# Two store semaphores for two ring buffers, and one chunk's statistics one mix slot later

## The edit

The stores out of x chunks 14 and 15 get a semaphore each, so that the load of z2 chunk 5 waits for the two stores of x chunk 14 alone, and that of chunk 6 for those of x chunk 15. Before, both loads waited for all four stores. The four quarters of chunk 5's statistics go from behind slots 10 to 13 to behind slots 11 to 14, counted from 0. The root and the factors of chunk 5 move by one slot with them.

```diff
-        st_S, st_A, st_Z, st_B = (sem(f"x1_stored_from_{w}") for w in "SAZB")
+        st_A, st_Z, st_B = (sem(f"x1_stored_from_{w}") for w in "AZB")
+        st_S = [sem(f"x1_stored_from_S{s}") for s in range(len(X_S))]
...
-        MIX_STATS = {GN_STATS + 1: 13, GN_STATS + 2: 20, GN_STATS + 3: MIXSLOTS - 5}
+        MIX_STATS = {GN_STATS + 1: 14, GN_STATS + 2: 20, GN_STATS + 3: MIXSLOTS - 5}
...
                     elif isinstance(before, tuple):
-                        sp.wait_ge(st_S, 32 * len(X_S))
+                        sp.wait_ge(st_S[X_S.index(before[1])], 32)
...
                     if part == 1:
-                        stored = st_S if k in X_S else st_A if k in X_A else st_Z if k in X_Z else st_B
+                        stored = st_S[X_S.index(k)] if k in X_S else st_A if k in X_A else st_Z if k in X_Z else st_B
```

## What the kernel has to compute

```python
x = x + _L0_conv_ref(_gn(x), fc_w, fc_b)    # group norm; 4x4 windows shifted, mixed by a 16x16 matrix
x = x + _L1_conv_ref(_gn(x), z2, z3, ...)   # group norm; triangle layer, below

def _L1_conv_ref(z1, z2, z3, ...):          # 256 x 256 pixels of 64 channels
    a, b_, c = _ln(z1), _ln(z2), _ln(z3)    # layer norm over channels
    z12 = _lin(a, l1) * sigmoid(_lin(a, g1))
    z13 = _lin(a, l2) * sigmoid(_lin(a, g2))
    p2 = _lin(b_, l3) * sigmoid(_lin(b_, g3))
    p3 = _lin(c, l4) * sigmoid(_lin(c, g4))
    z = einsum('bikc,bkjc->bijc', p2, z12) + einsum('bikc,bjkc->bijc', p3, z13)
    return elu(sigmoid(_lin(a, g5)) * _lin(_ln(z), l5))
```

## Baseline

| what | value |
|---|---|
| time, median of 2 runs | 457.42 us (456.67 to 458.16) |
| the profiled execution's own time | 457.66 us |
| its span on the slowest core, core 7 | 455.9 us |
| spans of cores 0 to 6 | 454.8, 451.2, 452.1, 449.7, 454.3, 450.5, 454.3 us |
| granted TensorE clock, mean of a core | 0.966 to 0.989 |
| busy share of TensorE, VectorE, GpSimd, ScalarE | 86%, 81%, 63%, 59% |
| VectorE idle ahead of L983 until a load of z2 or z3 ended | 10.1 us in 2 waits |

### Its profile

One profiled execution on the slowest core, in us unless ns is written; L12 is line 12 of the kernel. 1 busy time (PEld: TensorE's weight loads), 2 busy tenths in 40 slices (PEclk: granted clock), 3 DMA queues, 4 the chain that ended last, 5 costly groups with the idle time before them and its releaser, 6 DMA issues.

```text
span 455.9 us, 10446 instructions; the slowest of 8 cores (449.7 to 455.9 us)
## 1 busy us (share of the span) xinstructions
PE 393.4 (86%) x3876; PEld 319.1 (70%) x3876; DVE 369.3 (81%) x940; ACT 267.7 (59%) x548; POOL 285.7 (63%) x247
## 2 busy tenths in 40 slices
PE   0588548997999789899998899989899998997993
PEld 0256438642445678678787799879788888997892
DVE  2799997897999744767788886288999996799795
ACT  0136655263556575687886445667677775234795
POOL 0499795150644839989940065077999990892596
PEclk9999999898999989999999999998999999999998
DMA  8999994079774516358775890275555522805785
GB/s 213 331 344 339 341 340 139 16 197 371 225 266 170 201 63 275 138 185 314 247 241 178 234 194 4 93 186 124 168 180 183 185 95 65 215 1 143 197 284 209
DMA packets 51817, 89.97 MB, mean 197 GB/s; under 512 B 35124, under 2 KB 35510, under 8 KB 45112
## 3 DMA queue, kind: packets, MB, share of 16 engines
q1 hardware_dynamic: 44856, 72.54, 50.8%
q10 hardware_dynamic: 6912, 16.78, 10.4%
HBM read 68.34 MB, written 20.97 MB: 196 GB/s over the span
## 4 chain that ended last, share of the span: by engine, by line
PE 50%; DVE 16%; DMA 6%; POOL 6%; ACT 5%; issue 4%; ACTq 0%; POOLq 0%; DVEq 0%
PE ps L641 14%; PE ps L666 12%; DVE arena L983 10%; PE ps L656 9%; PE ps L615 5%; PE ps L625 5%; DMA arena<-x_cols 4%; POOL arena L588 2%; DMA arena<-z 2%; PE ps L595 1%; POOL arena L526 1%; POOL arena L517 1%; DMA x_rows<-arena 1%; PE ps L718 1%; PE ps L787 1%
## 5 line engine op out<-in xcount | busy, mean ns | idle before, releaser
L517 POOL TENSOR_TENSOR arena<-arena 128x512 f32<-128x512 f32 x126 | 154.2, 1243 | 127.3 <-DVE arena L1001 64.9
L641 PE MATMUL ps<-arena 64*128 64x128 f32 x1536 | 113.9, 287 | 5.2 <-DVE arena L1052 3.9
L641 PEld LDWEIGHTS ps<-arena 64*128 64x128 f32 x1536 | 98.3, 193 | 11.5 <-issue 9.1
L825 ACT ACTIVATE arena<-ps 128x512 f32<-128x512 f32 x96 | 57.4, 598 | 51.5 <-PE ps L641 22.6
L817 ACT ACTIVATE arena<-ps 128x512 f32<-128x512 f32 x128 | 76.1, 597 | 3.9 <-PE ps L615 2.2
L1034 DVE TENSOR_TENSOR arena<-arena 128x512 f32<-128x512 f32 x73 | 69.9, 966 | 4.9 <-POOL arena L517 4.8
L1052 DVE TENSOR_TENSOR arena<-ps,arena 128x512 f32<-128x512 f32 x76 | 51.6, 681 | 22.8 <-ACT arena L825 22.7
L718 PE MATMUL ps<-arena 128*128 128x512 f32 x128 | 59.6, 613 | 3.7 <-ACT arena L887 3.6
L520 POOL TENSOR_TENSOR arena<-arena 128x512 f32<-128x512 f32 x55 | 59.3, 1077 | 4.3
L983 DVE BATCH_NORM_STATS2 arena<-arena 128x6 f32<-128x128 f32 x256 | 53.5, 279 | 10.1 <-DMA arena<-z 10.1
L666 PE MATMUL ps<-arena 128*128 128x128 f32 x512 | 58.2, 276 | 2.5 <-DVE arena L1052 1.4
(11 more groups left out here) (128 smaller groups left out, 470.5 us busy)
## 6 DMA issues: line engine op xcount, KB each, us to landing
arena<-z SPq DMA_DIRECT2D x24, 1024.0 KB, 6.2
arena<-x SPq DMA_DIRECT2D x16, 1024.0 KB, 20.6
arena<-x_cols SPq DMA_DIRECT2D x12, 1024.0 KB, 6.7
x_cols<-arena ACTq DMA_DIRECT2D x16, 512.0 KB, 3.6
x_rows<-arena ACTq DMA_DIRECT2D x16, 256.0 KB, 4.1
sg_d<-arena ACTq DMA_DIRECT2D x16, 256.0 KB, 4.9
arena<-x_rows SPq DMA_DIRECT2D x4, 1024.0 KB, 6.0
arena<-x_cols SPq DMA_DIRECT2D x16, 256.0 KB, 7.4
```

The source lines that it names most:

```text
L517: pool.tensor_tensor(x, x, factor_ap(unit, shift_p, shift_3, shift_x), ALU.add).then_inc(shifted, 1)
L641: ins = pe.matmul(o, x, w, start=True, stop=True)
L825: act.activation(dst, src, ACT.Sigmoid).then_inc(sig, 1)
```

## Measured

Change in run time: -0.33%.

| | before | after |
|---|---|---|
| time, median of all executions | 457.65 us (42) | 456.07 us (43) |
| ratio after to before | | 0.9967, 95% interval 0.9953 to 0.9980 |
| 10th, 50th, 90th percentile of 39 executions each | 455.6, 457.4, 460.0 us | 455.1, 456.0, 457.2 us |
| the profiled execution: its time | 457.66 us | 455.44 us |
| its slowest span | 455.9 us, core 7 | 453.6 us, core 2 |

The kernel is 0.3% faster, about 1.5 us (0.9 to 2.2 us by the interval). In a few executions of either kernel, all above 470 us, some cores run at a lower granted clock; the medians in the first row contain them, and every other figure leaves them out. The percentiles tell where the gain is: the low end moved by 0.5 us, the high end by 2.8 us.

A forecast was written before the change was run, and what follows sets the result against it. VectorE was taken to bound the mix stage. Closing the holes brings core 7 to 455.9 - 2.8 = 453.1 us and core 0 to 454.8 - 2.2 = 452.6; 2.4 us off the 457.42 median gives 455.0 us, range 453.2 to 457.2.

The forecast's parts named there:

- The hole reaches the end: End of mix stage: later work waits for VectorE's last statistics, so the whole gap, 2.79 us on core 7, reaches the end.
- VectorE bounds the mix stage: Mix stage: VectorE takes statistics almost without a gap from 89 us, at 1.69 us a slot, except one 2.79 us hole.
- Nothing is added: Mix stage: the same statistics, roots and normalisations run; chunk 5's factors come about 1.1 us earlier than before.
- The load ends near 103.6 us on core 7, and VectorE asks at 105.9: Load of z2 chunk 5: starts near 96.1 us instead of 99.52, takes 7.46 us, and is there 2.3 us early.
- The change takes hold of both sides of the hole: Ahead of chunk 5's first quarter: load about 3.4 us earlier, VectorE asking one slot later; the 2.79 us hole closes entirely.
- So I take 2.4 us off the median: Whole kernel: from core 7's 2.8 us and core 0's 2.2 us, the median of 457.42 falls to 455.0 us, 0.5% faster.
- may have smaller gaps and set the time instead: Whole kernel: other cores, near 454.3 us, may have smaller gaps than cores 7 and 0 and set the time.
- The feared slower way: Loads and later stages align worse with TensorE; the gap's time returns as waits plus one 1.7 us slot: about 459 us.

## Review

### Why the prediction was right, and where its size was off

**The main cause.** The kernel became 0.3% faster (ratio 0.9967, 0.9953 to 0.9980) because VectorE no longer stands still for z2 chunk 5 in the middle of the mix stage. Before, that hole, the wait ahead of the chunk's first quarter of statistics, was 0 to 4.44 us on a core, 1.2 us on average over 24 core timelines of three traces; after, none of the eight cores has it, and the mix stage takes 62.9 to 63.1 us on each, where it took 62.7 to 68.1 us. Three other kernels, one with the split semaphores alone, one with the statistics one slot later alone, one with them three slots later, close all or most of it in different ways; together the slowest core gained 1.55 ± 0.44 us by them.

**"The hole reaches the end": right.** With the statistics asked for four slots earlier and the semaphores as before, the hole grew by 6.5 us on average, the mix stage by 7.5 us, the mean span of the eight cores by 8.0 us and that of the slowest by 7.4 us. What a hole costs beyond its own length is waits for TensorE, which stops during a long hole and comes back at a granted clock of 0.50.

**"VectorE bounds the mix stage": right only from the first quarter on.** Ahead of it TensorE sets the pace. After the change, on core 2, TensorE was busy for 16.00 of the 16.00 us from 89 to 105 us, and VectorE for 15.23; from 106 to 113 us VectorE was busy for all 7.00 and TensorE for 6.61. The 1.69 us a slot that the prediction took from its rows are TensorE's pace; with work in hand VectorE takes 1.52.

**"Nothing is added": wrong by 0.2 us.** A later first quarter keeps VectorE at TensorE's pace for longer. On cores without a hole or another wait the mix stage took about 62.7 us with the quarters as before, 62.9 us with them one slot later and 63.3 us three slots later.

**"The load ends near 103.6 us on core 7, and VectorE asks at 105.9": right in outcome.** The forecast has the load start 10.7 us and end 18.2 us after the first statistics of the stage, with VectorE asking after 20.5. In the trace after, it started after 7.8 us and ended after 16.9, and VectorE asked after 20.6: the margin was 3.6 us, where 2.3 was forecast. Two errors partly cancel. The forecast moved the start by the 3.4 us between the stores alone and so kept the 5.83 us that the last store of chunk 15 had taken on that core, while the last store of chunk 14 took 3.0 us; and the load took 9.1 us instead of 7.46.

**"The change takes hold of both sides of the hole": right, but they are two cures for one thing.** The prediction summed them into one closed hole, which was correct. Split semaphores alone left no hole on any core; the later slot alone left 1.00 and 1.35 us on two. With either alone the ratio was 0.9977 and 0.9973 (intervals to 1.0004 and 1.0006, so neither is clear of 1 by itself).

**"So I take 2.4 us off the median": the term that was mis-sized.** Measured were 1.5 us, and 456.07 us where 455.0 was forecast. The term took the holes of two late cores in one traced execution, 2.79 and 2.22 us, for what a typical execution loses. But the time is that of the slowest of eight cores, and the holes fall on them unevenly, from one execution to the next. Where a core with a large hole is also late otherwise, it sets the time, and closing the hole gains much; where the slowest core has none, nothing is gained. The executions fit this: the 90th percentile fell from 460.0 to 457.2 us, by 2.8 us, and the 10th from 455.6 to 455.1, by 0.5 us. The slowest core was 2.24 us behind the second slowest before, and 1.01 us after. The prediction named this (other cores "may have smaller gaps and set the time instead") but allowed only 0.4 us for it. That large holes made the late cores of the timed executions is inferred: only three executions of the kernel before were traced.

**The feared slower way**, loads in a worse alignment with later stages: not seen. Behind the mix stage a core took on average 305.16 us after and 305.21 to 305.90 us in the three traces before; with the semaphores alone it took 306.01 us, in one trace.

**What stays open.** By the traces the mean span of a core should have shrunk by 1.2 us. In the timed executions it shrank by 0.14 us with the whole change (40 executions after, not all on the same chip), and on one chip 0.45 ± 0.23 us with the semaphores alone and 0.26 ± 0.18 us over the three kernels that close all or most of the hole. So the holes of a typical execution are not known to be as large as the traced ones. The traced executions of before were longer than usual (mean span 452.5 us against 451.87 in 26 timed ones), which may be part of it. Why the transfers of one core are sometimes slower, 6.5 against 3.6 us for the same store, wasn't tested either.

### What to carry to other kernels

One semaphore that counts the stores out of several buffers makes each reload wait for the last store of all. Give each buffer its own where the reload is near the critical path. Moving the consumer one step later is a cure of nearly the same worth if the engine has other work to put first, but not a free one: here it left holes of 1.00 and 1.35 us on two cores and cost 0.2 us on the others, and three steps later cost 0.6 us and brought waits of up to 1.5 us for another engine. By the traces the semaphores alone are the better form (mix stage 62.79 us on average, with both edits 62.96); the timed executions do not tell the two apart.

Here the reason was time alone. The Trainium skill, in "DMA: Bandwidth & Descriptors", section "Why a DMA increments its semaphore by 16 and not by 1", advises "One semaphore per in-flight slot, not one per stream", for the other reason that partial counts of two transfers can add up to a full one. By that rule the change is the sound form too; no run here shows that hazard, as the old wait was for the full count of all four stores.

When a wait ends with a DMA, read it on every core and in more than one trace before sizing it. A time that is the maximum over cores gains less than the traced slowest core's wait, and gains most in its worst executions.

### What the runs showed of the hardware

The same 1 MB load took 6.6 to 9.6 us from issue to landing across the 24 core timelines of the kernel before, at the same place of the program. Sent 3 to 4 us earlier on most cores, among the stores, it took 6.7 to 9.1 us with the whole change and 7.1 to 9.9 us with the semaphores alone: the stores in flight did not slow it much, if at all.

The load did slow the stores. The last store of x chunk 15, 256 KB, took 2.9 to 6.5 us before (mean 3.5 over 24 core timelines), with no load beside it; after the change, with the load of chunk 5 sent at about the same time, it took 4.4 to 11.1 us (mean 8.0 over eight). The DMA view of core 7 shows it, issued at 93.68 us before and at 92.15 us after:

```profile
x_rows<-arena ACTq DMA_DIRECT2D x1, 256.0 KB, 5.8
```

```profile
x_rows<-arena ACTq DMA_DIRECT2D x1, 256.0 KB, 11.1
```

So the load of chunk 6, which waits for that store, went out 3.6 to 11.6 us behind that of chunk 5 instead of 0.4 us. It then took 9.3 to 10.5 us instead of 10.1 to 14.3, and landed 23 to 29 us after the first statistics of the stage instead of 22 to 26. VectorE asks for it after 33 us, and so this cost nothing. Before, on core 7, it is the longest of the three z2 loads of the stage, as the DMA row under the load's line (L439, from 85 to 151 us) shows:

```profile
DMA to landing us min/median/max: 6.3/7.5/10.8
```

TensorE's granted clock fell from 1.00 to 0.50, from 2.4 to 1.2 GHz, after long holes, in which TensorE had stopped as well: on core 1 with the statistics four slots earlier, where TensorE stood from about 99 to 106 us, it was 0.50 from 104 to 112 us and 1.00 again from 114 us on. In the kernel before it also fell to 0.50 for 2 us and more behind six of the seven holes above 2 us; behind the seventh, of 2.75 us, and behind one of 1.40 us it stayed at 1.00.
